# ScalarE fetches 48 gather chunks of pass three, one row per transfer, in place of GpSimd

### Which function is being tuned?

```python
h = relu(layernorm(x))
x = x + lightgcn(h, edge_index)              # two rounds of gather, scale, segment_sum
h = relu(layernorm(x))
W = einsum('tb,bio->tio', alpha, weight)     # 16 types
h_all = einsum('ni,tio->tno', h, W)          # 16 typed rows per node
msgs = h_all[edge_type, col] * norm_w[:, None]
out = segment_sum(msgs, row, num_segments=n) # pass three
out = layernorm(out) * gamma + beta + bias + h @ w_self
x = x + out
```

### What was edited?

Forty-eight chunks (97, 160, ... 3058, one in 63; none of them is in `EARLY`) are left out of GpSimd's list. For each of them ScalarE moves the chunk's column of 128 row numbers into one partition, loads them into registers 16 at a time, starts 128 transfers of one row each into a buffer (two of these are used in turn), waits for all, waits for the chunk's ring slot, and copies the buffer into it with one more transfer. The relay waits for that copy.

```diff
+    by_rows = list(range(3 * SLOTS + 1, CHUNKS - 2 * SLOTS, 63))
+    ROW_SEMS = 12
...
+        rows_buf = sb("rows_buf", [P, 2, P])
+        row_words = sb("row_words", [1, 2 * P], U32)
...
-                elif n not in early_at:
+                elif n not in early_at and n not in row_chunk:
                     filled[n % SLOTS // 2] += 16
...
+                            if k in row_chunk:
+                                u = row_chunk[k]
+                                sp.wait_ge(rows_copied[u % 2], 16 * (u // 2 + 1))
                         sp.sem_inc(landed[p], len(pair))
...
-                if n in early_at:
+                if n in early_at or n in row_chunk:
                     continue
                 after(pool, slot_free[2], n - SLOTS + 1)
...
+            def words_for(u):
+
+                at = column(by_rows[u])
+                act.dma_start(row_words[0:1, u % 2 * P:(u % 2 + 1) * P].rearrange("o (p e) -> o p e", e=1),
+                              idx_s[:, at:at + 1]).then_inc(words_in[u % 2], 16)
+
+            words_for(0)
+            for u, n in enumerate(by_rows):
+                if u + 1 < len(by_rows):
+                    words_for(u + 1)
+                act.wait_ge(words_in[u % 2], 16 * (u // 2 + 1))
+                after(act, rows_copied[u % 2], 16 * (u // 2))
+                for r in range(P):
+                    if r % 16 == 0:
+                        row = nc.values_load_multi_w_load_instructions(
+                            row_words[0:1, u % 2 * P + r:u % 2 * P + r + 16],
+                            engines=(mybir.EngineType.Activation,), min_val=0, max_val=N_PAD * TYPES - 1,
+                            skip_runtime_bounds_check_because="a key keeps a node below N_PAD and a type below 16")[1]
+                    act.dma_start(rows_buf[r:r + 1, u % 2, :].bitcast(I32), typed_d[bass.ds(row[r % 16], 1), :]) \
+                        .then_inc(rows_in[u % ROW_SEMS], 16)
+                act.wait_ge(rows_in[u % ROW_SEMS], 16 * P * (u // ROW_SEMS + 1))
+                act.wait_ge(slot_free[2], n - SLOTS + 1)
+                act.dma_start(ring3[:, n % SLOTS, 0:D], rows_buf[:, u % 2, :]).then_inc(rows_copied[u % 2], 16)
```

More of the change, by code:

```diff
@@ L151, in build @@
     assert HALF_SRC % GW == 0 and GC % 4 == 0 and CHUNKS > SLOTS > BEHIND
+    assert not set(by_rows) & set(EARLY)
     assert len(EARLY) == BATCHES * BATCH and BATCHES > STAGES and ORDER[:2] == [0, 1] and FULL > 2
@@ L370, in build @@
         early_stored = several("early_stored", STAGES)
+        words_in, rows_in, rows_copied = two("words_in"), several("rows_in", ROW_SEMS), two("rows_copied")
         s_loaded, out_stored = sem("s_loaded"), sem("out_stored")
@@ L424, in build @@
         early_at = {n: r for r, n in enumerate(EARLY)}
+        row_chunk = {n: u for u, n in enumerate(by_rows)}
         at_piece = {g: (sum(LC if h == FULL else GC for h in ORDER[:k]), sum(LS if h == FULL else GS for h in ORDER[:k]))
```

### What did one profiled run look like?

How to read it: one execution, slowest core, us unless ns; L and a number is a source line. 1 busy time by engine, 2 the same in 40 slices (tenths; PEclk the granted TensorE clock), 3 DMA queues, 4 the chain that set the end, 5 groups by cost and what they waited for, 6 DMA issues and landing times.

```text
span 11944.1 us, 120239 instructions
## 1 busy us (share of the span) xinstructions
PE 6027.7 (50%) x24339; PEld 5029.5 (42%) x24339; DVE 6172.3 (52%) x23041; ACT 1042.3 (9%) x2772; POOL 8992.4 (75%) x9482
## 2 busy tenths in 40 slices
PE   2444444444444444444455444468166666555655
PEld 2333344444444433334444444444055555444543
DVE  5555555555656555555433222234067776555656
ACT  2011111111111111111000000014000000000001
POOL 6777777777777777777777777777777777777777
PEclk8555555555655555555555555569566666555655
DMA  4222222222222222222222222239532332222222
GB/s 131 53 53 53 53 53 53 53 53 53 53 53 62 65 53 53 53 53 53 53 53 53 58 53 53 58 122 375 154 101 79 79 80 73 53 53 53 53 53 69
DMA packets 574249, 861.82 MB, mean 72 GB/s; under 512 B 164986, under 2 KB 406390, under 8 KB 561030
## 3 DMA queue, kind: packets, MB, share of 16 engines
q0 software_dynamic: 303136, 621.43, 20.1%
q1 hardware_dynamic: 208902, 106.10, 3.1%
q10 hardware_dynamic: 61536, 126.61, 2.9%
HBM read 682.97 MB, written 170.50 MB: 71 GB/s over the span
## 4 chain that ended last, share of the span: by engine, by line
POOL 69%; issue 23%; DMA 6%; PE 1%; SPq 1%; DVE 0%; ACT 0%; DVEq 0%; POOLq 0%; ACTq 0%
POOL rings L644 49%; POOL rings L670 16%; DMA rings<-typed_rows,base 3%; DMA typed_rows<-work 2%; POOL rings L658 2%; SPq L379 1%; POOL walk L631 1%; DMA typed_rows<-base 1%; PE bank L806 1%; PE bank L854 0%; SPq L559 0%; DVE base L1632 0%; DVE O L1569 0%; PE bank L791 0%; DMA tabs<-in_dst 0%
## 5 line engine op out<-in xcount | busy, mean ns | idle before, releaser
L644 POOL DMA_INDIRECT rings<-gather_table,walk x6250 | 5910.9, 946 | 1928.4 <-issue 1904.0
L791 PE MATMUL bank<-rings,O 128*128 x14064 | 3381.7, 420 | 4113.2 <-SPq L534 4066.4
L791 PEld LDWEIGHTS bank<-rings,O 128*128 128x128 f32 x14064 | 2951.4, 312 | 4557.0 <-issue 4556.7
L670 POOL DMA_INDIRECT rings<-typed_rows,base x2581 | 2459.9, 953 | 786.5 <-issue 735.7
L806 PE MATMUL bank<-rings,O 128*128 x7608 | 1979.2, 427 | 1544.8 <-SPq L556 1363.8
L1470 DVE TENSOR_TENSOR base<-base,bank 128x128 f32 x1758 | 505.9, 288 | 3978.2 <-PE bank L791 3961.6
L806 PEld LDWEIGHTS bank<-rings,O 128*128 128x128 f32 x7608 | 1633.3, 305 | 1890.6 <-issue 1882.7
L1632 DVE TENSOR_TENSOR base<-base,bank 128x129 f32 x3804 | 1100.6, 289 | 1476.8 <-PE bank L806 1463.3
L1460 DVE TENSOR_SCALAR O<-iota_f,walk 128x128 f32<-128x128 f32 x7032 | 1644.3, 311 | 0.1
L1569 DVE TENSOR_SCALAR O<-iota_f,tabs 128x128 f32<-128x128 f32 x3804 | 1407.1, 372 | 2.3
L969 ACT COPY bank<-base 128x256 f32<-128x256 f32 (+1 forms) x921 | 333.6, 362 | 4453.9 <-DVE base L1329 3849.9
(11 more groups left out here) (192 smaller groups left out, 1825.2 us busy)
## 6 DMA issues: line engine op xcount, KB each, us to landing
rings<-gather_table,walk POOLq DMA_INDIRECT x6250
typed_rows<-work ACTq DMA_DIRECT2D x66, 1024.0 KB, 8.0
rings<-typed_rows,base POOLq DMA_INDIRECT x3125, 2.6
early_rows<-rings SPq DMA_DIRECT2D x68, 512.0 KB, 7.1
rings<-early_rows SPq DMA_DIRECT2D x544, 64.0 KB
typed_rows<-base ACTq DMA_DIRECT2D x32, 1024.0 KB, 8.0
gather_table<-work SPq DMA_DIRECT2D x15, 448.0 KB, 4.7
residual<-work SPq DMA_DIRECT2D x14, 448.0 KB, 3.5
```

Of the source, the lines that this page charges most:

```text
L644: pool.indirect_dma_start(ring3[:, n % SLOTS, 0:D], None, tabs_d[p], rows_at(src_t[:, at:at + 1])) \
L670: pool.indirect_dma_start(ring3[:, n % SLOTS, 0:D].bitcast(I32), None, typed_d, rows_at(idx_s[:, column(n):column(n) + 1])) \
L791: mm = pe.matmul(to[:, 0:D], O[:, s % LEAD * SUP + q, :], rings[:, q * HW:][:, bass.ds(slot * (SUP * HW), D)], start=q == 0, stop=q == SUP ...
```

### What were the times without the change?

| what | value |
|---|---|
| median time (lowest to highest) | 11946.05 us (11945.16 to 11946.56) |
| profiled execution: time, span | 11945.95 us, 11944.1 us |
| busy, share of the span: GpSimd, VectorE, TensorE, ScalarE | 75%, 52%, 50%, 9% |
| chain that ended last: GpSimd, issue, DMA | 69%, 23%, 6% |
| gathers of pass three (line 670): count, busy, mean of one, idle before them | 2581, 2459.9 us, 953 ns, 786.5 us |

### What was expected?

GpSimd bounded pass three before; with the change ScalarE was to set the pace: 11886 us with 48 gathers gone, plus 1015 us of lost periods, less 50 us of run-ahead, about 12850 us, range 12050 to 13900.

### What happened to the run time?

Slower: a run takes 1.8% more time than it did.

The changed kernel takes 12154.5 us (median of four runs, 12151.3 to 12157.4) against 11945.6 us before in the same session: the ratio is 1.0175, 95% interval 1.0158 to 1.0193. It is slower by 209 us. That lies inside the stated range of 12050 to 13900 us, on the side that was forecast, but the forecast loss was 904 us, over four times as much.

A forecast was written before the change was run, and what follows sets the result against it.

The forecast's parts named there:

- Each gather that GpSimd need not do: Pass three, GpSimd's chain: each gather left out saves 1.25 us, so 48 save 60 us, ending at about 11886 us.
- ScalarE was taken as free: Pass three: the new work goes to an engine that idles there, but a late row chunk stops TensorE, then GpSimd.
- ScalarE's time for one chunk: Pass three: fetching one chunk by rows takes ScalarE about 85 us, which is its period, over both of GpSimd's budgets.
- Issue and address arithmetic of 128 rows: ScalarE's work per row chunk: issue at 0.35 us a row makes 45 us; address arithmetic adds 13 us.
- The 0.1 us a row for the arithmetic: ScalarE's row fetches: an estimate for address arithmetic on the registers, adding 13 us per chunk.
- Eight loads of 16 registers: ScalarE's loads per row chunk: 1.7 to 3.3 us each, 13 to 26 us for eight.
- The wait for the last row and the copy: End of each row chunk on ScalarE: some 4 us.
- The second half: Pass three after chunk 1,665: GpSimd needs 77.5 us between row chunks, so 22 periods lose 7.5 us each.
- The ring's run-ahead at the ends: Pass three, the ring of 32 chunks: its run-ahead at the ends gives back some 50 us of the loss.
- The sum: Whole kernel: 11886 us, plus 1015 us lost over 25 and 22 periods, less 50 us, is about 12850 us.
- The price of a transfer: ScalarE's queue: 0.43 us to issue and a 0.05 us gap; for a single row 0.35 us was taken.

### Why the mechanism was right and its size was not

The cause of the loss: in the first half of pass three ScalarE needs 64.3 us to fetch one chunk by rows (a row chunk), while GpSimd, the bound of the pass, would come to the next such chunk after 41 gathers of 1.25 us, 51 us. The ring of 32 slots is emptied in order, so one that comes late stops the pass: 21 times GpSimd stood still for 10.6 to 16.5 us, until ScalarE's copy had landed. These stops come to about 268 us; the 48 gathers that GpSimd no longer does give back 60 us; the difference is the measured loss of 209 us. With 32 of 128 rows left out, so that ScalarE needs about 49 us, the stall went entirely and the kernel took 11887.8 us, and with the chunks set 81 apart in place of 63 it took 11897.3 us, both faster than the 11944 us of the kernel before.

Point by point:

- *Each gather that GpSimd need not do was forecast to give 1.25 us.* Right. With row chunks only in the second half (23 of them) the kernel gained 28 us, and 23 x 1.25 = 29; with 37 of them 81 apart it gained 47 us, and 37 x 1.25 = 46.
- *ScalarE was taken as free, its work as costing nothing by itself, and a late row chunk as stopping the ring.* Right. With all rows fetched and copied to a place where nothing waits for them the time was 11943.8 us, the old one.
- *ScalarE's time for one chunk was put at about 85 us.* This step failed: it takes 64.3 us. Issue and address arithmetic of 128 rows were put at 45 + 13 = 58 us, and came to 51 us (eight groups of 16 rows at 7.67 us each, less 1.30 us for the load in each). The 0.1 us a row for the arithmetic in it had no line of a trace behind it; the arithmetic and a move took 0.037 + 0.029 us. Eight loads of 16 registers were put at 13 to 26 us, scaled from a load of 8 on SyncE that took 1.65 us; they took 1.30 us each, 10.4 us together. The wait for the last row and the copy, also without a line of a trace behind them, were put at 4 us and came to 2.9. The terms of the estimate add up to 75 to 88 us. The 85 us taken near their top leave 23 us for the loads, so the loads are the term that was mis-sized most, by some 13 of the 21 us.
- *The second half was forecast to lose 22 x 7.5 us too, as 85 us is over the 77.5 us that GpSimd needs there between two row chunks.* Wrong, and only because of the 85 us: 64.3 us is under 77.5 us, and the gathers run at the old pace, 401 in 500 us against 400.
- *The ring's run-ahead at the ends was forecast to give back some 50 us.* Right, with 60 us in place of 50: 25 periods of 64.3 - 51.2 us are 328 us, the stops came to 268. The first three periods and the last brought no stop of over 1.3 us, which makes some 50 of the 60 us.

The error of 21 us in the period explains nearly the whole miss: 25 x 21 + 22 x 7.5 = 690 us, and the forecast of 12850 us lay 696 us above the measured 12154.5. The same sum with 64.3 us for a chunk and nothing lost in the second half, 11886 + 25 x 13.3 - 50, gives 12168 us. The sum was also tried at about the period that was forecast: with 48 further rows for each chunk, a period of 87.4 us, the kernel took 12974.6 us in a single run, where the sum gives 12930. Some 29 of the 45 us between them lie after GpSimd's last gather, where the closing normalisation on ScalarE, begun late, was still under way; the sum had no term for that.

The price of a transfer was also read from rows that are not alike. The forecast took 0.43 us from transfers at the start of the kernel and called them small, but they write 128 partitions each; for a single row it marked them down to 0.35 us with the gap. A row's issue took 0.223 us, and with the gaps, but without the arithmetic, some 0.31 us. The Trainium skill (Perfetto Trace Analysis, "DMA Instruction — HWDGE (DVE, Sync)") says that the profiled time of a transfer whose descriptors the hardware makes is the issuing sequencer's, with descriptor generation in it, and not the movement of the data. The trace agrees: the last of 128 rows took 0.22 us on the queue, and landed 1.2 us after it had started.

### What carries over to other kernels?

Work that goes to an idle engine has a rate to keep, not just a place to be: compare its period with the time the bounding engine needs between two of the handed-over pieces, in each stage by itself. Here one stage had 51 us to offer and another 77.5 us, and the same work of 64.3 us lost some 268 us in the one and nothing in the other. Where the answer lies near such a limit, a small error in the period is multiplied by the number of pieces, so price the parts of the period low and high and give a range by the limit, not one middle value.

### What did the runs show that was not expected?

- A load of 16 registers from 32-bit words took 1.30 us on ScalarE (81 ns a register), while SyncE's and VectorE's loads of 8 registers from tables of 16-bit words take 1.65 and 1.83 us (206 and 228 ns a register). The Trainium skill (Runtime: NRT & Kernel Launch, "Instruction fetch mechanics") puts a register load at about 200 ns a register, with the loads in mind that the runtime adds to a kernel. The loads here are the kernel's own, from on-chip tables; SyncE's 206 ns is near that figure, ScalarE's 81 ns is not. Whether it is the width of the words, the engine or the number of registers was not tried.
- Transfers of one row of 512 B were issued every 0.38 us, address arithmetic included, and 6144 of them beside GpSimd's gathers left those at 953 ns, in the kernel in which nothing waited for the rows.
- ScalarE's late rows also held up its own closing work. With a period of 87.4 us it began the closing normalisation 56 us ahead of GpSimd's last gather, against 91 us in the kernel before, and the execution ended 54 us after the start of that gather, against 25 us.
